# A graph layer's edge sums: SyncE fetches 5 of the 391 gathered tiles row by row, with addresses from registers

## What was changed

SyncE, after the table is stored, fetches five tiles itself: places 97, 198, 199, 371 and 372 of the order. For each of a tile's 128 rows it loads one row number from `sidx` into a register and issues a DMA of that one row (512 bytes) into one of two `fetch` buffers. It waits for the set's indices, and from the third tile on for the sum that frees the buffer. GpSimd gathers the other 386 tiles, into a ring of 32 buffers.

```diff
+BY_SP = [(0, TILES[0] - 1), (1, TILES[1] - 30), (1, TILES[1] - 29), (LAST, TILES[LAST] - 20), (LAST, TILES[LAST] - 19)]
...
-GATHERS = len(ORDER)
+TOTAL = len(ORDER)
+GATHER_AT = [n for n, (i, t, _) in enumerate(ORDER) if (i, t) not in BY_SP]
+SP_AT = [n for n, (i, t, _) in enumerate(ORDER) if (i, t) in BY_SP]
+GATHERS = len(GATHER_AT)
...
-RG = 36
+RG = 32
...
+        fetch = sb("fetch", [P, 2, D], F32)
+        fetched = [sem(f"fetched{i}") for i in range(2)]
...
+            for s in range(RY):
+                sp.wait_ge(y_stored[s], stored(max(q for q in range(NB) if q % RY == s)))
+            for f, n in enumerate(SP_AT):
+                i, t, _ = ORDER[n]
+                sp.wait_ge(indices_ready, i + 1)
+                if f >= 2:
+                    sp.wait_ge(summed, SP_AT[f - 2] + 1)
+                for p in range(P):
+                    _, (row,) = nc.values_load_multi_w_load_instructions(
+                        sidx[p:p + 1, i, t:t + 1], engines=[mybir.EngineType.SP], min_val=0, max_val=NODES * TYPES - 1,
+                        skip_runtime_bounds_check_because="it is the row of a node and a type")
+                    sp.dma_start(fetch[p:p + 1, f % 2, :], table[bass.ds(row, 1), :]).then_inc(fetched[f % 2], 16)
...
-            for n in range(GATHERS):
+            for g, n in enumerate(GATHER_AT):
                 i = ORDER[n][0]
...
-                if n >= RG and n % GU == 0:
-                    pool.wait_ge(summed, min(n + GU, GATHERS) - RG)
+                if g >= RG and g % GU == 0:
+                    pool.wait_ge(summed, GATHER_AT[min(g + GU, GATHERS) - RG - 1] + 1)
                     nc.gpsimd.nop(nofuse=True)
-                gather(n)
+                gather(g)
...
-                pe.wait_ge(gathered[n % RG], 16 * (n // RG + 1))
+                if n in SP_AT:
+                    f = SP_AT.index(n)
+                    tile = fetch[:, f % 2, :]
+                    pe.wait_ge(fetched[f % 2], 16 * P * (f // 2 + 1))
+                else:
+                    g = GATHER_AT.index(n)
+                    tile = gath[:, g % RG, :]
+                    pe.wait_ge(gathered[g % RG], 16 * (g // RG + 1))
```

More of the change, by code:

```diff
@@ L67 @@
 ORDER += [(LAST, t, None) for t in narrow]
-GATHERS = len(ORDER)
+TOTAL = len(ORDER)
 WIDE_AT = [n for n, (_, _, w) in enumerate(ORDER) if w is not None]
 NARROW_AT = [n for n, (_, _, w) in enumerate(ORDER) if w is None]
-assert GATHERS == sum(NEW)
-RG = 36
+GATHER_AT = [n for n, (i, t, _) in enumerate(ORDER) if (i, t) not in BY_SP]
+SP_AT = [n for n, (i, t, _) in enumerate(ORDER) if (i, t) in BY_SP]
+GATHERS = len(GATHER_AT)
+assert TOTAL == sum(NEW)
+RG = 32
 RR = 12
@@ L350, in _, with gather @@
             iota(iota_node[:, :], [[1, NB * P]], 0, late_consts)
-            def gather(n):
-                i, t, _ = ORDER[n]
+            def gather(g):
+                i, t, _ = ORDER[GATHER_AT[g]]
                 nc.gpsimd.indirect_dma_start(
-                    out=gath[:, n % RG, :], out_offset=None, in_=table[:, :],
+                    out=gath[:, g % RG, :], out_offset=None, in_=table[:, :],
                     in_offset=bass.IndirectOffsetOnAxis(ap=sidx[:, i, t:t + 1], axis=0)
-                ).then_inc(gathered[n % RG], 16)
+                ).then_inc(gathered[g % RG], 16)
             for s in range(RY):
                 pool.wait_ge(y_stored[s], stored(max(q for q in range(NB) if q % RY == s)))
-            for n in range(GATHERS):
+            for g, n in enumerate(GATHER_AT):
                 i = ORDER[n][0]
-                if n == 0 or ORDER[n - 1][0] != i:
+                if g == 0 or ORDER[GATHER_AT[g - 1]][0] != i:
                     pool.wait_ge(indices_ready, i + 1)
                     nc.gpsimd.nop(nofuse=True)
-                if n >= RG and n % GU == 0:
-                    pool.wait_ge(summed, min(n + GU, GATHERS) - RG)
+                if g >= RG and g % GU == 0:
+                    pool.wait_ge(summed, GATHER_AT[min(g + GU, GATHERS) - RG - 1] + 1)
                     nc.gpsimd.nop(nofuse=True)
-                gather(n)
+                gather(g)
         @block.scalar
@@ L445, in _ @@
                 if bank < XG - 1:
-                    done = act.value_load(ends_i[0:1, 2 * bank + 1:2 * bank + 2], min_val=BEFORE_LAST + WIDE_DONE, max_val=GATHERS)
+                    done = act.value_load(ends_i[0:1, 2 * bank + 1:2 * bank + 2], min_val=BEFORE_LAST + WIDE_DONE, max_val=TOTAL)
                     act.wait_ge(summed, done)
                 else:
-                    act.wait_ge(summed, GATHERS)
+                    act.wait_ge(summed, TOTAL)
                 for q in range(nodes.start, nodes.stop):
@@ L701, in _ @@
             assert n < BEFORE_LAST
-            sums(2, GATHERS)
+            sums(2, TOTAL)
             for bank in range(XG):
@@ L847, in add_tile @@
                         last = nc.tensor.matmul(acc[:, bass.ds(col + c * P, P)], rowoh[:, m % RR, c * P:(c + 1) * P],
-                                                gath[:, n % RG, :], start=False, stop=False, skip_group_check=True)
+                                                tile, start=False, stop=False, skip_group_check=True)
                 else:
```

## What the kernel has to compute

```python
def _L0_gnn_ref(x, edge_index, edge_type, bases, coefficients, w_self):
    out = x @ w_self.T
    weights = jnp.einsum('rb,bio->rio', coefficients, bases)     # 16 types, 128 x 128
    row, col = (edge_index[0], edge_index[1])
    xc = x[col]
    msg = jnp.zeros((xc.shape[0], w_self.shape[0]), dtype=x.dtype)
    for r in range(n_rel):                                       # n_rel = 16
        sel = (edge_type == r)[:, None]
        msg = msg + jnp.where(sel, xc @ weights[r], jnp.zeros((), x.dtype))
    out = out.at[row].add(msg)
    return out

edge_index = jnp.stack([src, dst])                               # 50000 edges
x = _layernorm(x + _L0_gnn_ref(x, edge_index, edge_type_16, ...), axis=-1)   # x: 3125 x 128, float32
```

## Baseline

| | before |
|---|---|
| Time, median of 3 runs | 630.75 us (630.4 to 633.29) |
| The profiled execution's own time | 629.9 us |
| Its span in the profile | 628.1 us |
| TensorE (PE) busy | 499.5 us (80%) |
| GpSimd (POOL) busy | 390.3 us (62%) |
| VectorE (DVE), ScalarE (ACT) busy | 352.2 us, 355.7 us |
| DMA, mean over the span | 94 GB/s |

### One profiled run, no edit

How to read it: one execution, slowest core, us unless ns; L and a number is a source line. 1 busy time by engine, 2 the same in 40 slices (tenths; PEclk the granted TensorE clock), 3 DMA queues, 4 the chain that set the end, 5 groups by cost and what they waited for, 6 DMA issues and landing times.

```text
span 628.1 us, 11160 instructions
## 1 busy us (share of the span) xinstructions
PE 499.5 (80%) x3416; PEld 419.9 (67%) x3416; DVE 352.2 (56%) x1332; ACT 355.7 (57%) x876; POOL 390.3 (62%) x409
## 2 busy tenths in 40 slices
PE   7589999797767735887777676689999999787875
PEld 3468888376656525765555555469999999765665
DVE  8699737898675279987777662321212222323252
ACT  3745688999976300997777761603557764620202
POOL 4000000377777778777777777777777777777773
PEclk8889999879897977979999999759999999967576
DMA  8446689411211111111111211121111121111123
GB/s 246 162 176 261 251 363 370 184 52 52 55 52 55 52 52 45 48 50 52 53 54 52 56 50 51 43 55 52 55 51 55 51 55 52 56 51 55 50 82 106
DMA packets 25031, 59.12 MB, mean 94 GB/s; under 512 B 7734, under 2 KB 14496, under 8 KB 21776
## 3 DMA queue, kind: packets, MB, share of 16 engines
q0 software_dynamic: 12512, 25.65, 14.6%
q1 hardware_dynamic: 10794, 30.51, 12.6%
q10 hardware_dynamic: 1670, 2.26, 1.3%
HBM read 29.53 MB, written 28.86 MB: 93 GB/s over the span
## 4 chain that ended last, share of the span: by engine, by line
PE 37%; POOL 32%; issue 12%; DMA 11%; DVE 6%; ACT 1%; POOLq 0%; ACTq 0%
POOL gath L354 32%; PE ps L847 12%; PE ps L851 12%; DMA gath<-table,sidx 8%; PE ps L765 3%; PE ps L767 3%; PE ps L766 3%; PE ps L782 2%; DVE rank L534 1%; DMA bases_sb<-in_bases 1%; PE ps L726 1%; PE ps L856 1%; DVE rank L513 1%; DMA ytile<-weights 1%; DMA table<-ytile 1%
## 5 line engine op out<-in xcount | busy, mean ns | idle before, releaser
L354 POOL DMA_INDIRECT gath<-table,sidx x391 | 382.5, 978 | 229.1 <-DMA table<-ytile 110.2
L847 PE MATMUL ps<-gath,x_sb 128*128 128x128 f32 x1512 | 279.9, 326 | 89.2 <-DMA gath<-table,sidx 42.6
L847 PEld LDWEIGHTS ps<-gath,x_sb 128*128 128x128 f32 x1512 | 226.7, 222 | 135.4 <-issue 134.5
L645 DVE TENSOR_SCALAR x_sb<-iota_row,srow 128x256 f32<-128x256 f32 x378 | 135.1, 364 | 204.7 <-PE ps L847 199.9
L421 ACT ACTIVATE slotoh<-bases_sb,code_f 128x128 f16<-128x128 f16 x610 | 187.2, 388 | 73.8 <-DVE tileoh L602 72.1
L796 PE MATMUL ps<-tileoh,slotoh 128*128 128x163 f16 (+1 forms) x610 | 80.4, 241 | 4.7 <-ACT slotoh L421 4.7
L602 DVE TENSOR_SCALAR tileoh<-one_tile,tile_f 128x163 f16<-128x163 f16 (+1 forms) x305 | 83.8, 276 | 0.0
L430 ACT ACTIVATE ytile<-iota_node,snode 128x3200 f32<-128x3200 f32 x13 | 38.5, 2963 | 77.4 <-PE ps L851 61.4
L601 DVE TENSOR_SCALAR bases_sb<-one_slot,slot_f 128x128 f16<-128x128 f16 x305 | 78.7, 259 | 3.0 <-ACT slotoh L421 2.4
L414 ACT COPY ytile<-ps 128x512 f32<-128x512 f32 x100 | 58.3, 592 | 30.2 <-PE ps L767 23.7
L851 PE MATMUL ps<-gath,ytile 128*128 128x128 f32 x650 | 74.7, 275 | 0.0
(11 more groups left out here) (127 smaller groups left out, 243.4 us busy)
## 6 DMA issues: line engine op xcount, KB each, us to landing
table<-ytile SPq DMA_DIRECT2D x25, 1024.0 KB, 3.9
gath<-table,sidx POOLq DMA_INDIRECT x391, 2.5
out<-ytile SPq DMA_DIRECT2D x6, 256.0 KB
weights<-ytile SPq DMA_DIRECT2D x2, 512.0 KB, 3.7
ytile<-weights SPq DMA_DIRECT2D x2, 512.0 KB, 4.4
bases_sb<-in_bases ACTq DMA_DIRECT2D x1, 512.0 KB, 6.3
x_sb<-in_x ACTq DMA_DIRECT2D x1, 256.0 KB, 6.9
raw<-in_src SPq DMA_DIRECT2D x1, 75.0 KB, 8.2
```

What stands on the lines that cost most here:

```text
L354: nc.gpsimd.indirect_dma_start(out=gath[:, n % RG, :], out_offset=None, in_=table[:, :], in_offset=bass.IndirectOffsetOnAxis(ap=sidx[:, i, ...
L645: nc.vector.tensor_scalar(rowoh[:, m % RR, :], iota_row[:, :], srow[:, i, t:t + 1], None, ALU.is_equal).then_inc(rowoh_ready, 1)
L847: last = nc.tensor.matmul(acc[:, bass.ds(col + c * P, P)], rowoh[:, m % RR, c * P:(c + 1) * P], gath[:, n % RG, :], start=False, stop=Fals ...
```

## Forecast, written ahead of the run

GpSimd's gathers set the pace, but SyncE's row price decides: its last tiles end at 629 us, plus 15 us TensorE, 2.5 landing, 8 closing give a 655 us span, 657 us with 2 us more; range 623 to 800 us.

## Measured

The edit cost 22.6% of the run time.

| | before | after |
|---|---|---|
| Time, median | 631.08 us (630.4 to 633.29) | 773.99 us (773.5 to 774.67) |
| Ratio after / before | | 1.2258, 95% interval 1.2226 to 1.229 |
| The profiled execution's own time | 629.9 us | 773.5 us |
| Its span in the profile | 628.1 us | 771.7 us |
| GpSimd's gathers | 391, last start 619.0 us | 386, last start 707.8 us |

The change is 143 us slower. The page of the kernel after: the busy tenths of 40 slices (19.3 us each), then the chain that ended last.

What follows compares the result with a forecast made beforehand.

Steps and rivals of the forecast that it cites:

- GpSimd sets the pace, and five gathers fewer are worth 6.3 us if SyncE is in time.: GpSimd from 118.6 to 619.0 us: gathers 1.25 us apart; five fewer free 6.3 us if SyncE's 128 rows land by then.
- Four buffers fewer cost nothing.: GpSimd's ring of gather buffers: four fewer should cost nothing, as GpSimd hardly ever waits for TensorE.
- The price of one row decides.: SyncE's row fetches: plain issues 0.48 us apart plus an estimated 0.3 us load, 0.77 us a row, 99 us a tile.
- the case in which a load adds only 0.1 us and the kernel gets faster: SyncE's rows cost 0.57 us or less, nothing stalls, 6.3 us come off, 624.5 us; chance of faster 0.34.
- the 0.58 us that the due times allowed: SyncE's second and third tiles, from 225 to 373 us: (373 - 225) / 256 = 0.58 us a row allowed.
- The first tile is in time.: SyncE's tile at place 97: fetched from 118 to 217 us, ahead of its turn near 243 us.
- TensorE stops at place 199 for nearly 50 us, the third set's indices come near 432 us.: SyncE's rows end near 422 us; TensorE stops nearly 50 us; the indices, hanging on place 207, come near 432 us.
- The last two end at 629 us, the span at 655.: SyncE's last two tiles take until 629 us; TensorE 15, landing 2.5 and closing 8 us give a span of 655 us.
- The loss grows by over 500 us per microsecond of row cost.: SyncE's row cost: once the slack is gone, each microsecond adds more than 500 us, hence the wide range.

## Looking back

### Why the direction was right and the size wrong

The main cause of the measured outcome: SyncE needs 0.97 us for each row, in series (0.49 us of register load, 0.07 of address work, 0.265 of DMA issue, 0.14 of gaps), so a tile takes some 125 us, and in each of its two pairs of tiles the second comes too late. TensorE, which takes tiles in a fixed order, stops for 117 us at place 199 and for 63 us at place 372. With as many one-row DMAs but one register load per tile, so that a tile's DMAs all fetched the same row, the kernel took 624.79 us for 630.58 before.

- **GpSimd sets the pace, and five gathers fewer are worth 6.3 us if SyncE is in time.** Right. With one register load per tile all five were in time, and the kernel gained 5.8 us.
- **Four buffers fewer cost nothing.** Right. The smaller ring alone took 630.89 us for 630.58.
- **The price of one row decides.** Right as a mechanism. This is the step that failed in its size: "I estimate 0.3 us, so 0.77 us a row" (0.48 + 0.3 is 0.78). The load took a median of 0.49 us. All else in a row came to the 0.48 us that was taken for it: the issue was shorter than the 0.42 us of SyncE's first issues, 0.265 us, but the address work of 0.07 us and four gaps of 0.03 to 0.04 us took that back. The row was 0.97 us, and the missing 0.20 us is the load. That also rules out the case in which a load adds only 0.1 us and the kernel gets faster. The estimate came from TensorE's idle time ahead of two tiles (a weight load at 609.92 and a matmul at 617.24 us), said to follow loads of eight registers. Neither does: at 609.92 us TensorE waited for a gather, as the first row below says, with no load between those at 604.3 and 615.1 us, and the load ahead of 617.24 us is that of the last six tiles. The trace of the kernel before has rows of the loads themselves: TensorE's of up to eight values, and ScalarE's of one.

```profile
609.92 1.36 PE L847 MATMUL ps<-gath,x_sb 128*128 128x128 f32 x8 [1.20 <-DMA gath<-table,sidx]
...
L828 PEldq TENSOR_LOAD <-tcol x49: 546/593/1944, 128.2 to 615.1; - x49
...
L446 ACTq TENSOR_LOAD <-ends_i x6: 273/278/478, 525.2 to 591.7; - x6
```

Added to 0.48 us, their medians of 0.593 and 0.278 us would have put a row between 0.76 and 1.07 us. That is above the 0.58 us that the due times allowed, so the direction could be read from these rows; the measured 0.97 us lies between them. The prediction came to the right direction from rows that don't show the load, which is in part luck; it had given it a chance of 0.56. The Trainium skill, "DMA: Bandwidth & Descriptors", section "Latency and other measured facts", gives a floor of about 600 ns for a `tensor_load`. SyncE's loads took 492 ns in the median and 429 at the least, under that floor, so here the measured figure stands; it is nearer to it than the 300 ns that was taken.

- **The first tile is in time.** Right: it took until 242 us and not 217, and TensorE took it at 252 us.
- **TensorE stops at place 199 for nearly 50 us, the third set's indices come near 432 us.** The prediction had SyncE's third tile end at 422 us. The chain of consequences was right, its size was not: three tiles at 0.97 us a row after 118 us end at 492 us. The stop was 117 us, and the indices came at 501.9 us. SyncE had no pause in between, since its first tile ended after the second set's indices were there, at 224 us as estimated.
- **The last two end at 629 us, the span at 655.** They ended at 752 us: 502 + 256 x 0.975 (the mean per row over these two tiles). With the landing (1.2 us, not 2.5), 10 us of TensorE for the waiting tiles and 8 us of closing work that is the measured 771.7 us. The same sum, with the row at its measured price, gives the result.
- **The loss grows by over 500 us per microsecond of row cost.** Right, and it is why an error of 0.20 us in a row became one of 117 us in the time (773.99 for 657): all five tiles, 640 rows, stand in one chain, in which the first start is fixed and the wait for the last indices moves with the third tile.

Where the 143 us came from: with only the first three of the five tiles on SyncE, and so only the first stop, the kernel took 723.24 us in its one run. So the pair at places 198 and 199 costs about 93 us, and the pair at 371 and 372 about 51 us more. The first stop costs less than its 117 us, as GpSimd went on gathering for some 30 us, up to the end of the second set, before it lacked the third set's indices (94.8 us). The second costs less than its 63 us, as GpSimd gathered the 18 tiles behind it meanwhile: TensorE then added them in some 10 us, where 18 gathers at 1.25 us take 22.5 us.

### What to carry to other kernels

An idle engine has a capacity, and every piece of work given to it has a due time: multiply the price of the piece by their number and hold it against the window between the inputs and the turn, for each window. Work done item by item through registers paid a register load for each item here, 0.49 us that nothing hid. Three tiles that each had more than the 125 us they need gained 1.6 us, while two that had 134 us between them (242 to 376 us) cost 93. Before pricing such a step from an idle time, look in the trace for the rows of the same instruction on other engines. When a fixed order consumes the results, a late one stops everything behind it, also the makers of the next inputs.

### What the runs showed of the hardware that was not expected

- A register load of one value from SBUF by SyncE took 0.43 to 0.67 us (median 0.49), and it didn't overlap with the DMA issue before or after it. In the trace of the kernel before, a load of one value by ScalarE took 0.28 us in the median, and one of up to eight values by TensorE 0.55 to 0.78 us in all 28 loads before 400 us and 1.9 us in the 18 from 431 us on; why these differ stays open.
- The issue of a one-row DMA took 0.265 us with the address computed before each, and 0.225 us where one register served the whole tile, while SyncE's first issues at the kernel's start took 0.42 us. Without the loads a row came every 0.33 us.
- 640 DMAs of 512 bytes by SyncE held up neither each other (an issue took 0.316 us at most) nor the gathers' landing (median 2.5 us before and after); the last one landed 1.18 us after its issue.
